# Layer 1's experts in sorted fp32 blocks, with the recurrence beside the blocks

**Trace summary.** How to read it: one execution, slowest core, us unless ns; L and a number is a source line. 1 busy time by engine, 2 the same in 40 slices (tenths; PEclk the granted TensorE clock), 3 DMA queues, 4 the chain that set the end, 5 groups by cost and what they waited for, 6 DMA issues and landing times.

```text
span 1308.7 us, 17210 instructions
## 1 busy us (share of the span) xinstructions
PE 1061.9 (81%) x4648; PEld 758.2 (58%) x4648; DVE 538.9 (41%) x1355; ACT 383.7 (29%) x963; POOL 316.4 (24%) x327
## 2 busy tenths in 40 slices
PE   5952202678787999999999999897488998999996
PEld 4731101445555666767666666665356776888774
DVE  6520100266421232322244444345478558444443
ACT  2200000121122333333333333542124433434521
POOL 3177776000000000000133332205567110000112
PEclk9876555888887999999999999999779999999999
DMA  9994222000075555555577777354332101010001
GB/s 359 370 378 176 104 100 93 0 1 1 1 248 190 168 176 174 176 174 175 174 219 224 222 227 222 121 164 137 101 97 78 38 25 38 25 31 33 25 17 49
DMA packets 100189, 174.37 MB, mean 133 GB/s; under 512 B 13782, under 2 KB 64946, under 8 KB 99458
## 3 DMA queue, kind: packets, MB, share of 16 engines
q1 hardware_dynamic: 87810, 139.69, 32.3%
q0 software_dynamic: 12288, 33.57, 8.3%
HBM read 104.52 MB, written 68.68 MB: 132 GB/s over the span
## 4 chain that ended last, share of the span: by engine, by line
PE 66%; another core or an unknown queue 14%; issue 8%; DMA 4%; DVE 4%; ACT 2%; POOL 1%; SPq 1%; POOLq 0%; DVEq 0%; ACTq 0%
PE banks L824 17%; PE banks L845 12%; PE banks L872 6%; PE banks L874 5%; PE banks L873 5%; PE banks L808 3%; DMA xb<-xg 3%; PE banks L835 3%; PE banks L745 2%; PE banks L1040 1%; PE banks L798 1%; PE banks L704 1%; PE banks L679 1%; PE banks L753 1%
## 5 line engine op out<-in xcount | busy, mean ns | idle before, releaser
L824 PE MATMUL banks<-wgu,xt 128*128 x760 | 300.6, 478 | 2.1 <-ACT xt L1192 1.0
L554 POOL DMA_INDIRECT yk<-yg,slot_idx x128 | 123.8, 967 | 604.4 <-issue 425.0
L845 PE MATMUL banks<-wd,ht 88*128 88x256 f32 x760 | 198.0, 383 | 5.8 <-DVE ht L1621 3.8
L1621 DVE COPY ht<-banks 88x256 f32<-88x256 f32 x190 | 80.0, 421 | 228.3 <-PE banks L835 215.5
L543 POOL DMA_INDIRECT xg<-tok,slot_idx x128 | 125.4, 979 | 73.5 <-issue 37.1
L824 PEld LDWEIGHTS banks<-wgu,xt 128*128 128x128 f32 x760 | 119.9, 193 | 36.9 <-issue 27.6
L845 PEld LDWEIGHTS banks<-wd,ht 88*128 88x128 f32 x760 | 130.1, 191 | 17.8 <-DVE ht L1621 5.0
L704 PE MATMUL banks<-shd,sh_t 128*128 128x256 f32 x96 | 30.8, 468 | 121.0 <-issue 94.4
L1199 ACT ACTIVATE sg<-banks 128x176 f32<-128x176 f32 x190 | 60.2, 317 | 214.4 <-PE banks L824 179.6
L1628 DVE TENSOR_TENSOR hid<-sg,banks 128x176 f32<-128x176 f32 x190 | 64.2, 338 | 107.5 <-ACT sg L1199 105.9
L872 PE MATMUL banks<-xn_hi,w_gu_hi 128*128 128x512 f32 x224 | 102.0, 455 | 0.0
(11 more groups left out here) (254 smaller groups left out, 1493.7 us busy)
## 6 DMA issues: line engine op xcount, KB each, us to landing
wd<-in_wdn SPq DMA_DIRECT2D x190, 176.0 KB
xg<-zeros SPq DMA_DIRECT2D x38, 640.0 KB
xb<-xg SPq DMA_DIRECT2D x190, 128.0 KB
yg<-yb SPq DMA_DIRECT2D x190, 128.0 KB
w_raw<-in_moe SPq DMA_DIRECT2D x28, 384.0 KB
wgu<-in_wgu SPq DMA_DIRECT2D x1, 4576.0 KB, 18.3
wgu<-in_wgu SPq DMA_DIRECT2D x2, 2112.0 KB, 9.5
wgu<-in_wgu SPq DMA_DIRECT2D x1, 2464.0 KB, 10.5
```

The costliest lines, as they stand in the source:

```text
L554: pool.indirect_dma_start(yk[:, n % YK_RING, :], None, yg[h], bass.IndirectOffsetOnAxis(ap=slot_idx[:, t, k:k + 1], axis=0))\
L824: mm = pe.matmul(bank[2 + g % 2][:, 0:2 * F0], xt[:, g % 2, k, :], wgu[:, bass.ds(expert[0], 1), k, :].rearrange("p a n -> p (a n)"), star ...
L845: mm = pe.matmul(bank[7][:, 0:D], ht[:, g % 2, c, :], wd[:, g % WD_RING, c, :], start=c == 0, stop=c == 1, skip_group_check=True)
L1621: v.tensor_copy(ht[:, g % 2].rearrange("p c n -> p (c n)"), bank[6][0:FH, 0:D])\
```

**Starting point.**

| what | value |
|---|---|
| time, median of 3 runs | 1310.51 us (1302.37 to 1315.29) |
| the profiled execution's own time | 1310.51 us |
| its span | 1308.7 us |
| PE busy | 1061.9 us (81%) |
| PEld busy | 758.2 us (58%) |
| DVE busy | 538.9 us (41%) |
| ACT busy | 383.7 us (29%) |
| POOL busy | 316.4 us (24%) |
| moved by DMA | 174.37 MB |

**Task.**

```python
xn = _layernorm(x)                       # layer 1
# recurrence: S = exp(g_t) * S + k_t v_t ;  o_t = q_t S   (v is the layer's input)
go = o @ Wog.T + x @ Wig.T
attn = o * rsqrt(mean(o * o) + EPS) * g_weight * go * sigmoid(go)
# experts: softmax scores, 2 of 4 groups, then 2 of 8 experts per token
routed = sum over the 2 chosen n of  w_n * (silu(h @ gate_n.T) * (h @ up_n.T)) @ down_n.T
shared = silu(h @ sg.T) * (h @ su.T) @ sd.T
x = x + attn + routed + shared
```

**Patch.** Layer 1's routed experts are computed as layer 0's are: the two slots of each token are found from a one-hot mask with running sums, the normalised rows are scattered into DRAM slots, and for each half 23 blocks of 128 sorted rows run in fp32. The shared expert becomes 16 blocks per half (8 token tiles by 2 parts of its features), which read the normalised input directly. So 78 blocks follow layer 0's 190 in the same loop, and each result is gathered back twice per token. The high and low parts are gone from the recurrence also: its products are plain fp32. Its steps run beside the blocks, the gate products too, and its output is turned and added to `acc` tile by tile; the output is stored untransposed.

```diff
-TILES1 = -(-(E1 * F1 + SHARED) // P)
-UNITS1 = 4 * TILES1
+NB1 = HT * TOPK1 + E1 - 1
+SLOTS1 = NB1 * P
+SCATTERS1 = HT * TOPK1
...
+BLOCKS = [Block(0, _h, _b, True) for _h in range(2) for _b in range(NB)]
+for _h in range(2):
+    BLOCKS += [Block(1, _h, _b, False) for _b in range(2 * HT)] + [Block(1, _h, _b, True) for _b in range(NB1)]
...
+for _n in range(SCATTERS):
+    COMBINE_AT.setdefault(NB + 8 + _n, []).append(_n)
+    COMBINE_AT.setdefault(LAYER0_BLOCKS + 3 + _n * 2 // 5, []).append(SCATTERS + _n)
+for _n in range(SCATTERS1):
+    COMBINE_AT.setdefault(LAYER0_BLOCKS + SHARED1 + NB1 + 4 + _n, []).append(2 * SCATTERS + _n)
+    COMBINE_AT.setdefault(ALL_BLOCKS + _n // 2, []).append(2 * SCATTERS + SCATTERS1 + _n)
+PREP_AT = (NB + 8 + SCATTERS, LAYER0_BLOCKS + 3 + (SCATTERS - 1) * 2 // 5 + 1)
+RECUR_AT = PREP_AT[1] + LOGITS_AT + 2
+END_AT = max(RECUR_AT + LAST_STEP, max(COMBINE_AT) + 1)
```

GpSimd's order, and the gate products on TensorE:

```diff
-            outputs_in(0)
-            norm_parts(0)
-            outputs_in(1)
+            outputs_in(0, 0)
+            rows_out1(0)
+            outputs_in(0, 1)
...
+            rows_out1(1)
+            outputs_in(1, 0)
+            outputs_in(1, 1)
...
             def gate_product(c, m):
-                pe.wait_ge(o_lo_done, c + 1)
...
-                for k in range(KD):
-                    three(side[:], OG, (everything, k, slice(D + m * P, D + m * P + P)),
-                          XN, (everything, k, blk(c)), k == 0, False)
-                for k in range(KD):
-                    mm = three(side[:], OG, (everything, k, slice(m * P, m * P + P)),
-                               (a_hi, a_lo), (everything, k, c % 2, everything), False, k == 1)
-                mm.then_inc(go_mm, 1)
+                pe.wait_ge(o_done, NCH)
...
+                for k in range(KD):
+                    pe.matmul(bank[m][:], w1_raw[:, k, 2 * HEAD + D + m * P:2 * HEAD + D + (m + 1) * P],
+                              xn[:, k, blk(c)], start=k == 0, stop=False, skip_group_check=True)
+                for k in range(KD):
+                    mm = pe.matmul(bank[m][:], w1_raw[:, k, 2 * HEAD + m * P:2 * HEAD + (m + 1) * P],
+                                   o_t[:, k, blk(c)], start=False, stop=k == 1, skip_group_check=True)
+                mm.then_inc(go_mm, 1)
```

The loop on TensorE, for all blocks of both layers:

```diff
+            for g in range(END_AT):
+                nxt = BLOCKS[g + 1] if g + 1 < ALL_BLOCKS else None
+                if nxt:
+                    block_up(nxt, 0)
+                if g < ALL_BLOCKS:
+                    block_hidden_turn(BLOCKS[g])
+                if nxt:
+                    block_up(nxt, 1)
+                if g + 2 < ALL_BLOCKS and BLOCKS[g + 2].routed:
+                    block_turn(BLOCKS[g + 2])
+                steps(g, 0)
+                if g < ALL_BLOCKS:
+                    block_down(BLOCKS[g])
+                steps(g, 1)
```

More of the change, by code:

```diff
@@ L81, with __init__ @@
 STD_AT, WIDTH_AT, LOGITS_AT, ROUTE_AT = 0, 2, 6, 7
[L82 to L85, removed]
+PLACE_AT = ROUTE_AT + 6
+TABLE_AT = PLACE_AT + 2
+KQ_AT, DECAY_AT, CHUNKS_AT = 0, 2, 8
 MEAN_AT = CHUNKS_AT + NCH
[L87 to L96, removed]
+OUT_AT = MEAN_AT + NBLK + 1
+LAST_STEP = OUT_AT + 4 * NBLK
+class Block:
+    def __init__(self, layer, half, b, routed):
+        self.layer, self.half, self.b, self.routed = layer, half, b, routed
+        self.tile, self.part = HT * half + b // 2, b % 2
+        self.g = self.n = self.before = self.added = 0
+BLOCKS = [Block(0, _h, _b, True) for _h in range(2) for _b in range(NB)]
+for _h in range(2):
+    BLOCKS += [Block(1, _h, _b, False) for _b in range(2 * HT)] + [Block(1, _h, _b, True) for _b in range(NB1)]
+ROUTED = []
+_added = 0
+for _g, _k in enumerate(BLOCKS):
+    _k.g, _k.n, _k.before, _k.added = _g, len(ROUTED), len(ROUTED), _added
+    if _k.routed:
+        ROUTED.append(_k)
+    elif _k.part == 1:
+        _added += 1
+ALL_BLOCKS = len(BLOCKS)
+LAYER0_BLOCKS = 2 * NB
+SHARED1 = 2 * HT
+GATHERS = 2 * SCATTERS + 2 * SCATTERS1
+COMBINE_AT = {}
+for _n in range(SCATTERS):
[7 more added lines that the diff above has]
+END_AT = max(RECUR_AT + LAST_STEP, max(COMBINE_AT) + 1)
 SLOT_SUMS_AT = (2, 9)
@@ new lines, in build @@
+        e_bd = late("e_bd", [P, NCH, BATCH, CH])
+        rec_q = late("rec_q", [P, SEQ])
+        rec_k = late("rec_k", [P, SEQ])
+        run = late("run", [P, SEQ])
+        x_chunk = late("x_chunk", [P, 2, KD, BATCH, CH])
+        sc = late("sc", [P, 2, P])
+        ke = late("ke", [P, 2, P])
+        v_nat = late("v_nat", [P, 2, D])
+        s_st = late("s_st", [P, 2, D])
+        std = late("std", [P, 2, SEQ])
+        square = late("square", [P, 2, KD, BLK])
+        og_gate = late("og_gate", [P, KD, BLK])
@@ L267, in build @@
+        free = region(HI_AT, SP_AT)
+        w1_raw = free("w1_raw", [P, KD, 2 * HEAD + 2 * D])
+        shw1 = free("shw1", [P, 2, KD, 2 * F0])
+        shd1 = free("shd1", [FH, 2, 2, D])
+        o_t = free("o_t", [P, KD, T])
         xg = [nc.dram_tensor(f"xg{h}", (SLOTS, D), F32).ap() for h in range(2)]
         yg = [nc.dram_tensor(f"yg{h}", (SLOTS, D), F32).ap() for h in range(2)]
+        xg1 = [nc.dram_tensor(f"xg1{h}", (SLOTS1, D), F32).ap() for h in range(2)]
+        yg1 = [nc.dram_tensor(f"yg1{h}", (SLOTS1, D), F32).ap() for h in range(2)]
@@ L283, in build @@
         gla_in = sem("gla_in")
-        raw_in = [sem(f"raw_in{b}") for b in range(2)]
+        wgu1_in = sem("wgu1_in")
+        shared1_in = sem("shared1_in")
+        fill1_in = sem("fill1_in")
+        scat1_in = [sem(f"scat1_in{h}") for h in range(2)]
         stored = sem("stored")
@@ L445, in _ @@
             fill(1)
+            for h in range(2):
+                for first in range(0, NB1, FILL_ROWS):
+                    r = min(FILL_ROWS, NB1 - first)
+                    sp.dma_start(xg1[h][first * P:(first + r) * P, :].rearrange("(p r) d -> p (r d)", r=r),
+                                 zeros[:, 0:r * D]).then_inc(fill1_in, 16)
             sp.wait_ge(attn_added, NT)
@@ L450, in _, with block_rows @@
             sp.wait_ge(table_done, 2)
-            def block_rows(g):
-                h, b = divmod(g, NB)
-                if b == 0:
+            def block_rows(k):
+                x, y = (xg, xg1)[k.layer], k.n % XB_RING
+                if k.b == 0 and k.layer == 0:
                     for s in range(SCATTER_DEPTH):
[L456 to L459, removed]
@@ L475, in load_tile @@
[L475 to L482, removed]
-            experts_in(1)
[L484 to L490, removed]
+                        sp.wait_ge(scat_in[s], 16 * of_ring(SCATTERS * (k.half + 1), s, SCATTER_DEPTH))
+                elif k.b == 0:
+                    sp.wait_ge(scat1_in[k.half], 16 * SCATTERS1)
@@ new lines, in block_rows, with down_weights @@
+                if k.n >= XB_RING:
+                    sp.wait_ge(x_tp, k.n - XB_RING + 1)
+                sp.dma_start(xb[:, y, :], x[k.half][k.b * P:(k.b + 1) * P, :]).then_inc(xb_in[y], 16)
+            def down_weights(k):
+                s = k.n % WD_RING
+                src = (wdn0, wdn1)[k.layer]
+                if k.layer == 0:
+                    e = sp.value_load(table[0:1, k.half, k.b:k.b + 1], min_val=0, max_val=E0 - 1)
+                else:
+                    if k.b == 0:
+                        sp.wait_ge(table1_done, k.half + 1)
+                    e = sp.value_load(table1[0:1, k.half, k.b:k.b + 1], min_val=0, max_val=E1 - 1)
+                if k.n >= WD_RING:
+                    sp.wait_ge(d_mm, ROUTED[k.n - WD_RING].g + 1)
+                sp.dma_start(wd[:, s].rearrange("p a n -> p (a n)"),
+                             src[bass.ds(e, 1), :, :].rearrange("a p n -> p (a n)")).then_inc(wd_in[s], 16)
@@ new lines, in block_out @@
+            def block_out(k):
+                y = (yg, yg1)[k.layer][k.half]
+                sp.wait_ge(y_done, k.n + 1)
+                sp.dma_start(y[k.b * P:(k.b + 1) * P, :], yb[:, k.n % YB_RING, :]).then_inc(y_st[k.n % YB_RING], 16)
+            for k in BLOCKS[0:4]:
+                block_rows(k)
+            for k in BLOCKS[0:2]:
+                down_weights(k)
+            experts_in(1)
+            for g in range(ALL_BLOCKS + 1):
+                if g >= 1 and BLOCKS[g - 1].routed:
+                    block_out(BLOCKS[g - 1])
+                if g + 2 < ALL_BLOCKS and BLOCKS[g + 2].routed:
+                    down_weights(BLOCKS[g + 2])
+                if g + 4 < ALL_BLOCKS and BLOCKS[g + 4].routed:
+                    block_rows(BLOCKS[g + 4])
@@ L491, in _ @@
                 if g in (4, 10):
                     experts_in(2 + (4, 10).index(g))
-                if g == SPLIT1_AT - 4:
-                    sp.wait_ge(gu_mm, NB + 64)
[L496 to L505, removed]
+                if g == 16:
+                    sp.dma_start(shw1[:], sh_gu1).then_inc(shared1_in, 16)
+                    sp.dma_start(shd1[:], sh_dn1).then_inc(shared1_in, 16)
+                    sp.dma_start(w1_raw[:], w_gla).then_inc(gla_in, 16)
```

(295 more changed lines are left out.)

730 lines of the change are left out of this document (197 added, 533 removed).

**Predicted.** TensorE was taken to bound the kernel where the change acts. Gathers until 977, blocks 119, recurrence 86, round trips 15 and tail 29 sum to 1226 us, against 1310.5; predicted 1224 us, range 1180 to 1268.

**After the run.** The edit cost 4.3% of the run time.

The changed kernel takes 1384.0 us (median of 12 runs, 1351.4 to 1406.9) against 1306.0 us for the kernel before beside it (12 runs, 1296.5 to 1317.5), which is 1384.0 / 1306.0 = 1.06 times as long. By the undisturbed runs alone, which are three of the changed kernel's twelve (median 1364.2 us, the profiled one not among them), the ratio is 1.0433, with a 95% interval of 1.0356 to 1.0509: slower. The profiled execution after has a span of 1381.7 us.

The account below looks back on a forecast made before the run.

Parts of the forecast that it names:

- The blocks of layer 0 stay as they are, and end near 890 us: Layer 0's last block ends near 890 us; steady pace 2.50 us a block, all of it matmul.
- The gathers take until 977 us: Layer 0's second half: 64 gathers, one after the other, last to about 977 us; some 29 blocks run in their shadow.
- 49 blocks, 86 us of recurrence and 15 us of round trips behind them: 220 us: TensorE after the gathers: 33 routed and 16 shared blocks, 119 us; fp32 recurrence 86 us; waits between engines 15 us.
- A new tail of 29 us: After the last block: rows stored, 16 gathers at about 1.25 us, the last landing after 2.69 us, output stored; 29 us.
- The way to slower that I named: Waits in shared in-order queues hold each of the last 49 blocks to 6.8 us, ending at 1339 us; slower: chance 0.04.

**Why the prediction was wrong.**

The main cause, shown: in each of layer 0's 190 blocks TensorE's queue reads the expert's number from SBUF into a register. The change rewrote the function that issues a block's first product, and in doing so moved that read behind the wait for the block's turned rows. The pace went from 2.50 to 3.19 us, and layer 0 ended 106 us later. With the read alone put ahead of the wait again the changed kernel took 1290.0 us, 94 us under its median of 1384.0 and 74 under its median of 1364.2; with the read alone put behind the wait in the kernel before, that took 1401.1 us instead of 1306.8, 94 us more. By either median that is more than the change lost (78 or 58 us). Not all that layer 0 lost is the read: its 190 blocks took 124 us more than before, of which 81 went with the read put first. The cause of the other 43 stays open (below).

**The blocks of layer 0 stay as they are, and end near 890 us.** This is the step that failed: they ended at 994.8 us. I took the pace of 2.50 us from the trace and carried it over to both layers, since the products are the same. I had read the function in the diff as one that only gained cases for layer 1, and did not compare the order of its waits and its register read line by line. At 2.50 us TensorE had no idle time in a block, so a latency of 0.64 us that comes onto its queue has nowhere to hide: 0.43 us show as a gap and about 0.26 us as a first product that no longer overlaps its neighbour.

**The gathers take until 977 us.** Mis-sized. I paced 64 gathers by the first 14, at about 1.3 us each, 84 us. They took 101 us, 1.58 us each, much as before the change (893 to 992 us, 1.55 each). Most of them follow each other at 1.25 us; twelve waited for VectorE to combine an older one and so free one of the six buffers, 19.7 us in all. That combining is placed step by step among the blocks. From layer 0's last hidden turn to the end of the gathers' steps it took 1104 - 995 = 109 us, against 87 us forecast.

**49 blocks, 86 us of recurrence and 15 us of round trips behind them: 220 us.** Too small by 26 us: it took 246 us, from 1104 to 1350. TensorE was busy for 213 of these, against 205 for the blocks and the recurrence in the sum, and idle for 33, against 15. The term for round trips was too small: one wait alone held TensorE for 17.6 us, VectorE standing for a gather that GpSimd issues behind 16 scatters. With that combining put seven steps later, the wait left the trace, smaller ones took its place, and the time fell by 3 us in the median, which is inside the spread.

**A new tail of 29 us.** Right: the last block's products end near 1351.7, and the store, 16 gathers at 1.25 us and the output fill the time to 1381.7.

Adding up from the forecast's own sum of 1226 us: 106 us at the end of layer 0, 22 us in the gathers' stretch and 26 us behind it give 1380, against a span of 1381.7.

**The way to slower that I named**, every block behind layer 0 held to the old unit's 6.8 us by waits between the engines, was not what happened: a block with a chunk beside it took 4.37 us. The time came out on the slow side by another way.

With the read put first the changed kernel took less than the kernel before, but by 17 us and not the 82 forecast (1290.0 against 1306.8). In that run's trace layer 0 ends at 908.6 instead of 888.6 us, the gathers' stretch takes 23 us more than forecast, and the stretch behind it about 25 us more. Of the 43 us that its 190 blocks take more than before, 26 fall in the last thirty, 117 us where they took 91, in which the first half's routing and its 16 scatters for layer 1 now run: TensorE is idle there for 22 us instead of 5, and busy for 95 instead of 85, at a mean granted clock of 0.87 instead of 1.00. The other 17 fall in the first half. What exactly holds the engines there was not tried and stays open.

So that run's smaller total doesn't yet show that the change pays: behind layer 0 it gained 34 us (386 instead of 420), but the 190 blocks before lost 43. It ended earlier than the kernel before because its first block's hidden tile was turned at 347.5 instead of 370.3 us. That start came at 327 to 353 us in the four profiled kernels with the change, and at 359 and 370 in the two without it. Whether the change moves it, or it only scatters, was not tried.

**What to carry to other kernels.**

When a loop body is rewritten to serve a second case, compare the order of its register reads and its waits with the old one, even where no arithmetic changes: a read that a queue carries out itself belongs ahead of the wait that ends last, as far ahead as its operand allows. A pace at which the limiting engine has no gap is a warning as well as a measure, since any latency that joins its queue is paid in every round. And the pace of a chain of transfers is taken from all of it, not from its first ones, which seldom had to wait for a buffer.

**What was not expected of the hardware.**

A register read from SBUF by TensorE's queue costs 0.64 us when it stands open (0.88 us from the rows' being ready to the first weights load, against 0.24 us without it), and next to nothing when it can start under the products of the block before (2.49 to 2.54 us a block, against 2.50). The load from the table is 0.30 us of it; the rest is the register work behind the load and the steps between. The same read behind a wait that had long been met was also free: 1286.8 us with the read between the two waits, 1290.0 us with it ahead of both.

In layer 1 the reads behind the wait cost nothing measurable, though each routed block has one: from layer 0's last hidden turn to the end it took 387 us with them so placed, and 386 us with them first. Why they are free there was not tried.
